# Loads in another order, K's first half in plain fp32 for two token tiles, and new engine orders

## The edit

The loads go out in the order x tile 0, x tile 1, K's first half (one transfer of 256 KB where there were two of 128 KB), x tiles 2 and 3, K's second half. ScalarE's queue gets a first transfer of 16 rows of 64 bytes of K's weights into a buffer that nothing reads (`touch`). Tile 1 times K's first half becomes a plain fp32 product, as tile 0's is, so three fp32r products become one fp32 product of the same size. Eight fillers stand where ten stood, tile 2's input is centred on ScalarE like tile 3's (`ON_ACT`), and the lists of steps of all engines and the banks are written anew; so are those of the later stages, of which the cut below leaves the rest out. GpSimd now makes the low parts of K's two halves ahead of the work on the rope tables.

```diff
--- before.py
+++ after.py
...
-STATISTICS = [0, 3, 1, 2]
-X_TURNED = [0, 3, 1, 2]
-X_FULL = [0]
-X_HIGH = [0, 3, 1, 2]
-X_LOW = [3, 1, 0, 2]
-SCALED_ROPE = [0, 1, 2, 3]
+STATISTICS = [0, 1, 2, 3]
+X_TURNED = [0, 1, 2, 3]
+X_FULL = [0, 1]
+X_HIGH = [1, 2, 0, 3]
+X_LOW = [1, 0, 3, 2]
+SCALED_ROPE = [0, 2, 3, 1]
...
+        touch = sbuf("touch", [16])
...
-            def load_first(half, part=0, parts=1):
-                cols = slice(half * KV + part * KV // parts, half * KV + (part + 1) * KV // parts)
-                sp.dma_start(w_raw[:, W_K, cols], w_attn[W_K][:, cols]).then_inc(first_loaded[half + 2 * part], 16)
+            def load_first(half):
+                sp.dma_start(first_half(half), w_attn[W_K][:, half * KV:(half + 1) * KV]).then_inc(first_loaded[half], 16)
 
             def load_w(i):
                 sp.dma_start(w_raw[:, i], w_attn[i]).then_inc(w_loaded[i], 16)
@@ -300,9 +300,9 @@
                 sp.dma_start(t_raw[:, i], w_ffn[i]).then_inc(t_loaded[i], 16)
 
             load_x(0)
-            load_x(1, 3)
-            load_first(0, 0, 2)
-            load_first(0, 1, 2)
+            load_x(1)
+            load_first(0)
+            load_x(2, 2)
             load_first(1)
             sp.dma_start(rope_all[:, TILES * HD // 2:], rope).then_inc(rope_loaded, 16)
             load_w(W_V)
@@ -313,6 +313,7 @@
             load_t(DOWN)
             for g in range(KVH):
                 load_w(W_O + g)
+            sp.wait_ge(touched, 16)
...
-            def full_first(name):
-                until_free(pe, name)
+            def full(name, half, first=False, last=False):
+                if first:
+                    until_free(pe, name)
                 pe.wait_ge(x_copied, through(X_FULL, tile_of(name)))
-                for part, loaded in enumerate((first_loaded[0], first_loaded[2])):
-                    pe.wait_ge(loaded, 16)
-                    cols = slice(part * KV // 2, (part + 1) * KV // 2)
-                    nc.tensor.matmul(ps(name)[:, cols], x_full[:, X_FULL.index(tile_of(name)), 0], first_half(0)[:, cols],
-                                     start=part == 0, stop=False, skip_group_check=True)
+                pe.wait_ge(first_loaded[half], 16)
+                mm = nc.tensor.matmul(ps(name), x_full[:, X_FULL.index(tile_of(name)), half], first_half(half),
+                                      start=first, stop=last)
+                if last:
+                    mm.then_inc(projected, 1)
 
             def high(name, halves=(0, 1), last=False):
                 if halves[0] == 0:
@@ -500,101 +502,99 @@
             pe.wait_ge(warm_set, 1)
             warm_up(WARM_UPS)
             turn_x(0)
-            fill(10)
-            full_first("k0")
+            fill(8)
+            turn_x(1)
+            full("k0", 0, first=True)
+            full("k1", 0, first=True)
+            turn_x(2)
             turn_x(3)
-            turn_x(1)
+            high("k1", halves=(1,))
+            high("k2", halves=(0,))
+            high("k2", halves=(1,))
+            high("k0", halves=(1,))
             high("k3", halves=(0,))
-            turn_x(2)
-            low_input("k3", halves=(0,))
-            high("k1", halves=(0,))
-            low_input("k1", halves=(1,))
-            low_input("k3", halves=(1,))
-            low_input("k1", halves=(0,))
-            high("k0", halves=(1,))
-            high("k2", halves=(0,))
+            high("k3", halves=(1,))
             low_input("k0", halves=(1,))
             low_weights("k0", halves=(1,), last=True)
-            high("k1", halves=(1,))
-            low_weights("k1", halves=(1,))
-            high("k2", halves=(1,))
-            high("k3", halves=(1,))
+            low_input("k2", halves=(0,))
+            high("v0")
+            low_input("v0")
+            low_weights("k3", halves=(1,))
+            low_input("k1", halves=(1,))
+            low_input("k2", halves=(1,))
+            low_weights("k2", halves=(0,))
+            low_weights("k2", halves=(1,), last=True)
+            high("v2")
+            low_input("k3", halves=(0,))
+            low_weights("k1", halves=(1,), last=True)
+            low_weights("k3", halves=(0,))
+            low_weights("v0", last=True)
+            low_input("k3", halves=(1,), last=True)
             high("v1")
-            low_weights("k1", halves=(0,), last=True)
-            low_input("k2", halves=(1,))
-            high("v0")
-            low_weights("k3", halves=(0,))
-            low_weights("k2", halves=(1,))
-            low_input("k2", halves=(0,))
-            low_weights("k3", halves=(1,), last=True)
-            low_weights("k2", halves=(0,), last=True)
-            low_input("v0")
-            low_input("v1")
-            low_weights("v0", last=True)
-            high("v2")
-            low_weights("v1", last=True)
+            low_weights("v1")
+            low_input("v1", last=True)
             low_input("v2")
+            low_weights("v2", last=True)
             high("q1")
-            low_input("q1")
-            low_weights("v2", last=True)
+            low_weights("q1")
+            low_input("q1", last=True)
+            high("q0")
+            turn("k3")
+            low_input("q0")
+            high("v3")
+            low_weights("v3")
+            low_weights("q0", last=True)
             high("q2")
-            low_weights("q1", last=True)
             low_input("q2")
-            high("q0")
+            low_input("v3", last=True)
+            turn("q1")
+            low_weights("q2", last=True)
             high("q3")
-            low_weights("q2", last=True)
-            low_input("q0")
-            turn("k3")
             low_input("q3")
-            turn("q1")
             sum_state(0)
-            high("v3")
             low_weights("q3", last=True)
-            low_weights("v3")
-            low_input("v3", last=True)
+            turn("q0")
+            sum_state(1)
+            total(UP, 2)
             turn("q2")
-            low_weights("q0", last=True)
-            total(UP, 2)
-            sum_state(1)
+            from_state(1)
             turn("q3")
-            from_state(1)
-            turn("q0")
             score(1)
+            from_state(0)
+            from_own(1)
             from_state(2)
-            from_own(1)
...
             statistics(0)
             centre(0)
             input_full(0)
+            statistics(1)
+            centre(1)
+            input_full(1)
+            statistics(2)
             statistics(3)
-            statistics(1)
-            statistics(2)
-            centre(1)
-            centre(2)
-            input_lo(3)
             input_lo(1)
             input_lo(0)
+            input_lo(3)
             input_lo(2)
             rotate("k0")
             add_sine("k0")
-            rotate("k1")
-            add_sine("k1")
-            feature("k0")
             rotate("k2")
             add_sine("k2")
+            feature("k0")
+            rotate("k3")
+            rotate("k1")
+            add_sine("k3")
+            add_sine("k1")
+            rotate("q1")
+            feature("k2")
+            add_sine("q1")
             feature("k1")
-            rotate("k3")
-            add_sine("k3")
-            rotate("q1")
-            add_sine("q1")
-            feature("k2")
+            feature_turned("k3")
+            rotate("q0")
             rotate("q2")
+            add_sine("q0")
+            feature_turned("q1")
             add_sine("q2")
-            feature_turned("k3")
-            feature_turned("q1")
             rotate("q3")
             add_sine("q3")
-            rotate("q0")
-            add_sine("q0")
             rescale(UP, 2)
...
+            act.dma_start(touch[0:16], w_attn[W_K][0:16, 0:16]).then_inc(touched, 16)
             act.wait_ge(round_set, 1)
             s.activation(warm, neg_round, ACT.Tanh)
 
@@ -776,8 +777,6 @@
 
             def split_first(half):
                 act.wait_ge(first_loaded[half], 16)
-                if half == 0:
-                    act.wait_ge(first_loaded[2], 16)
                 s.activation(weights(0, W_K, half), first_half(half), ACT.Copy).then_inc(first_hi[half], 1)
 
             def split_w(i):
@@ -839,62 +838,63 @@
                 act.wait_ge(featured, through(FEATURED, u))
                 s.activation(split_of(0, u), rotated_of(u), ACT.Copy).then_inc(high_split, 1)
 
-            input_hi(0)
+            split_first(0)
+            centre(2)
+            input_hi(1)
             centre(3)
-            input_hi(3)
-            split_first(0)
-            input_hi(1)
             split_first(1)
             input_hi(2)
+            input_hi(0)
+            input_hi(3)
             split_w(W_V)
             split_w(W_Q)
+            split_w(W_Q + 1)
             clip("k0")
             exponential("k0")
-            split_w(W_Q + 1)
-            clip("k1")
+            values(0)
+            clip("k2")
             split_w(W_Q + 2)
-            exponential("k1")
```

(233 more changed lines are left out.)

## The computation

```python
xn = layernorm(x)                                   # over the last axis, eps 1e-5
q, k, v = xn @ Wq.T, xn @ Wk.T, xn @ Wv.T           # 16 heads of 128 for q, 4 for k and v
q, k = rope(q), rope(k)
qf, kf = elu(q) + 1, elu(k) + 1
# causal linear attention, each k/v head shared by 4 q heads
# state_s = sum over t<=s of kf_t v_t^T ;  z_s = sum of kf_t
attn = (qf @ state) / (qf . z + 1e-6)
ternary = lambda w: clip(round(w / mean|w|), -1, 1) * mean|w|
ffn = (silu(xn @ ternary(W_up).T) * (xn @ ternary(W_gate).T)) @ ternary(W_down).T
out = x + attn @ Wo.T + ffn
```

## The kernel as it stood

| | |
|---|---|
| measured time | 60.7 us, median of 3 (60.63 to 65.23) |
| the profiled execution | 60.56 us, its span 58.7 us (first to last instruction, slowest core) |
| spans of the 8 cores | 57.8 to 58.7 us |
| busy: PE, ACT, POOL, DVE | 52.6, 43.0, 41.1, 39.9 us |
| granted TensorE clock | 1.00 in every slice |

### Its profile

The page is one execution under the profiler, slowest core; times in us unless marked ns, Lnnn a source line. Parts: engine busy times, 40 slices in busy tenths (PEclk is TensorE's granted clock), DMA queues, the critical chain, the costliest instruction groups (busy, mean ns, idle before and its releaser), DMA issues.

```text
span 58.7 us, 996 instructions; the slowest of 8 cores (57.8 to 58.7 us)
## 1 busy us (share of the span) xinstructions
PE 52.6 (90%) x327; PEld 44.2 (75%) x327; DVE 39.9 (68%) x82; ACT 43.0 (73%) x62; POOL 41.1 (70%) x38
## 2 busy tenths in 40 slices
PE   0999955979999999999999999999999999999910
PEld 0338732747878887898799999899898989999900
DVE  3064973219999999999999397589928689254020
ACT  4501584175899999999999999999999999740000
POOL 5200080699999999995098999999999999930000
PEclk9999999999999999999999999999999999999999
DMA  0398979999999999999998400000000000000002
GB/s 0 114 311 135 165 198 333 324 327 335 302 296 341 346 380 313 352 243 290 346 338 299 184 3 6 0 0 0 11 0 0 0 0 0 0 0 0 0 0 89
DMA packets 2740, 9.36 MB, mean 159 GB/s; under 512 B 304, under 2 KB 816, under 8 KB 2352
## 3 DMA queue, kind: packets, MB, share of 16 engines
q1 hardware_dynamic: 2736, 9.31, 51.4%
HBM read 9.18 MB, written 0.13 MB: 159 GB/s over the span
## 4 chain that ended last, share of the span: by engine, by line
PE 74%; DMA 13%; SPq 4%; POOL 3%; issue 1%; DVE 1%
PE bank L341 24%; DMA rope_all<-rope 13%; PE bank L453 10%; PE bank L447 7%; PE bank L477 6%; PE bank L439 6%; PE bank L400 5%; PE bank L430 5%; PE bank L408 4%; PE bank L496 3%; PE bank L415 3%; SPq L294 2%; POOL w_split L913 2%; PE bank L422 1%; SPq L290 1%
## 5 line engine op out<-in xcount | busy, mean ns | idle before, releaser
L918 POOL TENSOR_TENSOR w_split<-w_raw,w_split 128x1024 fp32r<-128x1024 f32 x9 | 21.4, 2410 | 0.0
L341 PE MATMUL bank<-w_split,xt 128*128 128x512 f32 x69 | 17.7, 402 | 1.7 <-ACT w_split L781 1.3
L341 PEld LDWEIGHTS bank<-w_split,xt 128*128 128x128 f32 x69 | 12.4, 188 | 5.3 <-DVE xt L623 1.2
L787 ACT ACTIVATE w_split<-w_raw 128x1024 fp32r<-128x1024 f32 x9 | 9.4, 1052 | 2.2 <-DMA w_raw<-w_attn 2.2
L922 POOL TENSOR_TENSOR turned_split<-feat,turned_split 128x512 fp32r<-128x512 f32 x5 | 6.4, 1282 | 2.2 <-ACT turned_split L840 2.1
L634 DVE TENSOR_TENSOR bank<-bank,rope_all 128x512 f32<-128x512 f32 x8 | 5.5, 693 | 2.1 <-PE bank L341 2.1
L453 PE MATMUL bank<-w_split 128*128 128x256 f32 x48 | 6.9, 287 | 0.0
L453 PEld LDWEIGHTS bank<-w_split 128*128 128x128 f32 x48 | 6.2, 190 | 0.2
L950 POOL TENSOR_SCALAR t_raw<-t_raw,inverse 128x2048 f32<-128x2048 f32 x3 | 6.0, 1985 | 0.2 <-DVE inverse L656 0.2
L825 ACT ACTIVATE tern<-t_raw,neg_round 128x2048 fp32r<-128x2048 f32 x3 | 6.0, 2009 | 0.0
L821 ACT ACTIVATE tern<-t_raw 128x2048 fp32r<-128x2048 f32 x3 | 5.7, 1915 | 0.0
(11 more groups left out here) (75 smaller groups left out, 93.7 us busy)
## 6 DMA issues: line engine op xcount, KB each, us to landing
w_raw<-w_attn SPq DMA_DIRECT2D x9, 512.0 KB, 12.1
t_raw<-w_ffn SPq DMA_DIRECT2D x3, 1024.0 KB, 17.1
x_in<-x SPq DMA_DIRECT2D x1, 384.0 KB, 3.4
rope_all<-rope SPq DMA_DIRECT2D x1, 258.0 KB, 7.6
w_raw<-w_attn SPq DMA_DIRECT2D x2, 128.0 KB, 3.6
w_raw<-w_attn SPq DMA_DIRECT2D x1, 256.0 KB, 7.0
x_in<-x SPq DMA_DIRECT2D x1, 128.0 KB, 2.4
out<-x_in SPq DMA_DIRECT2D x1, 128.0 KB, 1.9
```

The source lines that it names most:

```text
L341: mm = nc.tensor.matmul(ps(name), xt[:, s, half, columns(tile_of(name))], weights(low, chunk_of(name), half), start=first, stop=last, skip ...
L787: s.activation(split(0, i), w_raw[:, i], ACT.Copy).then_inc(w_hi[i], 1)
L918: p.tensor_tensor(split(1, i), w_raw[:, i], raw(split(0, i)), ALU.subtract).then_inc(w_lo[i], 1)
```

## A guess before measuring

TensorE was taken to bound the kernel: start 9.7, plus 1.4 for six products, 0.65 gap and 43.5 stretch gives 55.3; about 0.8 of stalls makes its end 56.1 against 56.0. Forecast 60.6 us, 8 in 10 between 59.5 and 61.8.

## Measured

Slower: a run takes 1.4% more time than it did.

The changed kernel took 61.76 us (median of 5, 61.55 to 67.05) where the kernel before took 61.13 in the same comparison. The ratio is 1.0138 with a 95% interval of 1.0082 to 1.0194: slower by 1.4%, clear of noise and inside 2%. The profiled execution took 62.34 us, its cores' spans 58.6 to 59.9 us.

A forecast was written before the change was run, and what follows sets the result against it.

The forecast's parts named there:

- a gain as the stronger risk: Head loads: touch removes slow early transfers, K's second half and V land 1.5 us sooner, 59.4 us; over 2% faster 0.17.
- what the start waits for: Head: TensorE's start needs K's second half loaded and split; 10.27 - 0.6 = 9.7 us.
- the 9.04 that the forecast had: Head: load of K's second half, its split at 9.64 us before, expected some 0.6 us sooner.
- the 0.6 us: Head: fewer 1 KB packets and the early touch may bring K's second half in some 0.6 us sooner.
- 0.65 us for a gap before V: After nine products: high V waits for V's weights, split until 13.06 us; a TensorE gap of about 0.65 us.
- 0.8 for VectorE: Sums for q0, now turned third from last: VectorE reaches them later than TensorE asks, about 0.8 us of stalls.
- 46.4 us: TensorE from start to end: 1.4 for six more products, 0.65 gap, 43.5 old stretch, about 0.8 stalls.
- the forecast of TensorE's end: End of TensorE's work: 56.1 us against 56.0 before, no difference worth measuring.

The follow-up runs named there:

- the head repaired: Changed kernel with x tiles 2 and 3 loaded ahead of K's first half and VectorE's statistics of both ahead of tile 1's copy: ratio to before 0.9985.

## Review

### Why the prediction was wrong

The forecast was 60.6 us, no difference, with a gain as the stronger risk. The kernel took 61.76 us against 61.13, a ratio of 1.0138 (1.0082 to 1.0194): a loss of 1.4%. The time lies inside the forecast range of 59.5 to 61.8, but it is a loss clear of noise where none was forecast.

**The main cause.** TensorE's first fp32r product starts late, at 10.9 us on the average core where it was 9.7, because x tiles 2 and 3 are in use late. Two things hold them one behind the other: their load lands at 8.1 us instead of 6.0, since K's first half now stands ahead of it in the queue, and VectorE takes their statistics only after the copy of tile 1, which ends at about 8.1. On five cores it was the load that released these statistics, on three the copy. ScalarE centres both tiles ahead of its split of K's second half, so that split starts at 10.1 on average, though the weights landed at 9.3. The first fp32r product of the new order needs it. With the two tiles loaded ahead of K's first half and their statistics taken ahead of the copy, and nothing else altered, the first product came at 10.1, TensorE ended at 55.7 instead of 56.5, and the ratio to the kernel before was 0.9985 (0.9929 to 1.0041). Undone singly, the load order gave 1.0113 and VectorE's order 1.0147, with intervals that both overlap the changed kernel's and not that of both undone. So it is shown that the two together are the cause, and not how they share it. Of the loss some 0.6 us is in the cores' spans (59.0 against 58.4); about 0.3 us stands between the longest core span and the measured time, where it is not explained. On average it too was gone with both undone.

**The step that failed: what the start waits for.** The prediction took the split of K's second half to begin when its load lands, put that landing 0.6 us earlier than before, and so had TensorE start at 9.7. All three were wrong. The load landed later (9.3 against 8.9 on average before, and against the 9.04 that the forecast had). On seven of eight cores the split waited less than 0.1 us for it, and otherwise for the steps ahead of it in ScalarE's list. Of the 1.2 us by which the start missed its forecast of 9.7, 0.8 is this wait of a split whose data was there (10.1 against 9.3), 0.3 the landing. And the move of the x tiles, which the diff shows in two lines, was not priced at all. The trace of before held the warning: ScalarE's centring of tile 3 waited for VectorE's moments (0.52 us on core 5), and on every core K's first half had landed 1.3 to 2.0 us before ScalarE came to its split. So its list, with the statistics ahead of it, was already on the path.

**The number of cores.** The forecast said that TensorE's unbroken stretch waited for GpSimd's low part of K until 12.46 us, and that the split of K's second half waited for its load. Both were read from the trace of one core, and both hold on that core alone: there K's first half had landed by 5.7 us. On the other seven it landed at 7.2 to 8.2, the split of the second half found its data there, and TensorE worked from its first fp32r product, at 9.4 to 10.3, without a wait over 0.15 us. The wait that the new order was to take away was hardly there to be taken. The landing of one and the same transfer differs by 2.5 us between the cores, and a head made of loads has to be read on all of them.

**The small first transfer.** ScalarE's early transfer of a few rows of K's weights was given part of the 0.6 us. Without it the ratio was 1.0196 (1.0131 to 1.0260), and K's first half landed at the same 6.5 us on average on seven of the eight cores, at 10.2 on the eighth. No effect is shown.

**The plain product.** The prediction took tile 1's plain product, in place of three fp32r products of 0.237 us, as free: done in time that was idle anyway. With the three put back the kernel took 61.60 and 61.72 us, with the same mean span of 59.0, and TensorE's end was at 56.4. That time was indeed partly idle (without the plain product TensorE waited 0.62 us there on core 5). But the order then opens with an fp32r product that needs K's second half; with the three put back it opens with one that needs the first half alone, and that came 1.0 us sooner (9.9). The one made up for the other.

**What held, and what was mis-sized.** TensorE bounds the kernel from the first fp32r products on, and the time moved with that start: with the head repaired it took the same 45.6 us from there to its end. Behind it the prediction added 0.65 us for a gap before V and 0.8 for VectorE. Measured were 0.2 to 0.3 us, for a low part of x, on seven cores, and 0.5 us on the two slowest (cores 2 and 4), which waited for VectorE's rope step of k3. From the first product to the end it had 46.4 us; the average was 45.6. That error of 0.8 hid most of the one in the start (1.2 us), and by luck the forecast of TensorE's end was off by 0.4 us only.

**A chain that the slowest cores show.** On core 2 the wait of 0.53 us for that step goes back to a late load of Q's weights: landed at 16.5, split by ScalarE, and only then k0's clip and exponential, which VectorE needed before it went on to k3. The chain of waits:

```profile
5.32 11.21 DMA w_raw<-w_attn
...
16.55 1.06 ACT w_split L786
17.61 0.49 ACT bank L800
...
18.74 0.65 DVE feat L643
...
20.05 0.69 DVE feat L635
...
20.78 2.14 PE bank L342 x8
```

The new list of ScalarE puts that split ahead of k0's clip; the old one had it behind. On such cores it adds to the loss. How much of the 1.4% it makes was not tried apart, but with the head repaired the wait was on no core of the profiled execution, and the loss was gone.

### What to carry to other kernels

In a kernel whose engines follow fixed lists, a load is late for everything that stands behind its first user in that user's list. Moving one transfer ahead of another is priced by following the one that was moved back, through each list, to the first work of the bounding engine. Where the head waits for loads, read it on every core: the slowest core's page is one sample of eight. And a product moved into idle time is not free if what follows it then opens with work whose operands come later.

### What the runs showed of the hardware

TensorE's clock fell when it waited in the head. With x tiles 2 and 3 late in the old kernel it stood idle for 2.46 us on one core; the granted clock was then 0.55 in 11 to 13 us and 0.60 in 13 to 15, and that core's span was 60.9 us. In the changed kernel with both transposes ahead of the plain products it waited 1.50 us and had a clock of 0.50 from 10 to 12 us. At full clock the two plain products took 1.88 us, there they took 3.27. The length of one wait does not decide it: in that same execution core 7 waited 2.32 us and kept a clock of 1.00, while core 2 waited 1.17 us and stood at 0.50 from 9 to 12 us. The Trainium skill, "TensorE: Matmul & The Clock Gate", Part 1, says that the clock has two levels, 1.2 and 2.4 GHz, chosen by how busy the array has lately been. The traces agree: 0.50 is the lower of the two, and full clock came back under steady work.

The order of the queue showed in every landing: x tile 1, K's first half, x tiles 2 and 3, K's second half landed in that order on all eight cores of the changed kernel. The Trainium skill, "DMA: Bandwidth & Descriptors", Queues, rings and completion order, says that each DMA engine consumes descriptors in ring order. By that rule whatever is put ahead delays the rest, and the trace agrees: 256 KB ahead of tiles 2 and 3 cost them 2.1 us (8.1 against 6.0). Over all profiled kernels they landed at 5.8 to 6.2 us on average of the cores where they stood ahead of K's first half, and at 7.3 to 8.1 where they stood behind it. K's second half has the same bytes ahead of it in either order, and yet landed at 8.0 to 8.9 in the five kernels of the first kind and at 8.8 to 9.3 in the five of the second; why was not found. From slice 7 on the page after shows 297 to 374 GB/s until the loads end. In slices 4 to 6 it shows only 56 to 204 GB/s, and 135 to 198 before. What slows the first transfers was not found.
